# One wide VectorE operation for the mask, the sign and the last minimum of a softmax row

**Profiler page.** The page is one execution under the profiler, slowest core; times in us unless marked ns, Lnnn a source line. Parts: engine busy times, 40 slices in busy tenths (PEclk is TensorE's granted clock), DMA queues, the critical chain, the costliest instruction groups (busy, mean ns, idle before and its releaser), DMA issues. The chain is left out here.

```text
span 2239.5 us, 50457 instructions
## 1 busy us (share of the span) xinstructions
PE 2086.5 (93%) x14448; PEld 1907.3 (85%) x14448; DVE 1730.7 (77%) x4804; ACT 1359.7 (61%) x3239; POOL 1101.4 (49%) x1080
## 2 busy tenths in 40 slices
PE   6849999999999999999999999999999999999868
PEld 6848888898888888888888888888888898888668
DVE  7857778777777787788777777787887777777666
ACT  6725666666656656666656666666666666666444
POOL 4445555545544555555445444555555445544133
PEclk9969999999999999999999999999999999999879
DMA  5562111111213111111212111111221111111054
GB/s 185 198 209 74 45 40 42 39 42 47 78 37 86 47 47 42 46 41 42 74 51 69 42 47 47 47 47 42 83 81 39 39 47 43 38 41 47 10 175 156
DMA packets 107735, 148.41 MB, mean 66 GB/s; under 512 B 10752, under 2 KB 71936, under 8 KB 106752
## 3 DMA queue, kind: packets, MB, share of 16 engines
q1 hardware_dynamic: 104768, 136.88, 21.7%
q10 hardware_dynamic: 2880, 10.49, 1.4%
HBM read 76.02 MB, written 20.97 MB: 43 GB/s over the span
## 5 line engine op out<-in xcount | busy, mean ns | idle before, releaser
L1024 ACT ACTIVATE probs<-ps_s,neg_max 128x512 f32<-128x512 f32 (+3 forms) x768 | 442.3, 579 | 431.9 <-DVE neg_max L1144 431.7
L1151 DVE TENSOR_TENSOR pt_lo<-ps_t,pt_hi 128x512 fp32r<-128x512 f32 (+3 forms) x768 | 425.1, 553 | 353.8 <-ACT pt_hi L1031 345.5
L956 POOL TENSOR_TENSOR qk_lo<-qk_raw,qk_hi 128x512 fp32r<-128x512 f32 x256 | 328.3, 1293 | 504.3 <-ACT qk_hi L1008 504.3
L1031 ACT ACTIVATE pt_hi<-ps_t 128x512 fp32r<-128x512 f32 (+3 forms) x768 | 374.2, 492 | 244.5 <-PE ps_t L1308 244.0
L1308 PE MATMUL ps_t<-idn,probs 128*128 128x128 f32 x2304 | 383.2, 277 | 32.7 <-ACT probs L1024 28.1
L1308 PEld LDWEIGHTS ps_t<-idn,probs 128*128 128x128 f32 x2304 | 266.4, 140 | 86.4 <-ACT probs L1024 59.0
L1138 DVE TENSOR_REDUCE part_max<-ps_s 128x1 f32<-128x512 f32 (+3 forms) x640 | 334.3, 522 | 0.5 <-PE ps_s L1298 0.4
L1298 PE MATMUL ps_s<-qk_hi 128*128 128x512 f32 (+3 forms) x768 | 304.3, 396 | 9.0 <-issue 7.7
L1319 PE MATMUL ps_c<-pt_hi,v_hi 128*128 128x512 f32 (+3 forms) x776 | 272.4, 351 | 28.5 <-DVE pt_lo L1151 28.5
L1319 PE MATMUL ps_c<-pt_lo,v_hi 128*128 128x512 f32 (+3 forms) x776 | 270.5, 349 | 0.0
L1319 PE MATMUL ps_c<-pt_hi,v_lo 128*128 128x512 f32 (+3 forms) x776 | 270.3, 348 | 0.0
(11 more groups left out here) (120 smaller groups left out, 5688.5 us busy)
## 6 DMA issues: line engine op xcount, KB each, us to landing
qk_raw<-rot SPq DMA_DIRECT2D x256, 128.0 KB, 2.3
qk_raw<-qk_raw SPq DMA_DIRECT2D x128, 128.0 KB, 2.2
raw_q<-in_L_attn_Wq_dram SPq DMA_DIRECT2D x34, 256.0 KB, 2.6
raw_k<-in_L_attn_Wk_dram SPq DMA_DIRECT2D x34, 256.0 KB, 2.5
raw_v<-in_L_attn_Wv_dram SPq DMA_DIRECT2D x33, 256.0 KB, 2.6
raw_o<-in_L_attn_Wo_dram SPq DMA_DIRECT2D x32, 256.0 KB, 2.7
x<-x SPq DMA_DIRECT2D x16, 512.0 KB, 3.8
ffn_x_in<-in_L_attn_x_dram ACTq DMA_DIRECT2D x10, 512.0 KB, 4.3
```

The source lines that it names most:

```text
L956: pool.tensor_tensor(qk_lo[:, kind, h, toks], qk_raw[:, kind, h, toks], f(qk_hi[:, kind, h, toks]), ALU.subtract).then_inc(qk_lo_done, 1)
L1024: act.activation(probs[:, s % 2, CH * c:CH * c + k], ps_s[:, ci % 3, 0:k], ACT.Exp, bias=neg_max[:, s % 4:s % 4 + 1], accum_out=den[:, h, ...
L1031: act.activation(pt_hi[i // 4][:, 4 * c:4 * c + k // P, P * (i % 4):P * (i % 4) + P], ps_t[:, ci % 2, 0:k].rearrange("p (j q) -> p j q", q ...
L1151: dve.tensor_tensor(pt_lo[i // 4][:, at[0], at[1]], ps_t[:, ci % 2, 0:k].rearrange("p (j q) -> p j q", q=P), f(pt_hi[i // 4][:, at[0], at[ ...
```

**Starting point.**

| | before |
|---|---|
| time, median of 3 runs | 2241.18 us (2240.47 to 2242.33) |
| span of the profiled execution | 2239.5 us |
| TensorE matmul busy | 2086.5 us, 93% |
| VectorE busy | 1730.7 us, 77% |
| ScalarE busy | 1359.7 us, 61% |
| GpSimd busy | 1101.4 us, 49% |
| mean granted TensorE clock | 0.979 |

**Task.**

```python
q, k, v = (split_heads(layernorm(x) @ W) for W in (Wq, Wk, Wv))
q, k = rope(q), rope(k)
scores = einsum('bhqd,bhkd->bhqk', q, k) / sqrt(128)
scores = where(triu(ones((s, s), bool), k=1), -1e30, scores)
attn = softmax(scores)
x = x + merge_heads(einsum('bhqk,bhkd->bhqd', attn, v)) @ Wo
```

**Modification.** The additive mask becomes 512 columns wide, with zeros ahead of the triangle. For a row's last chunk of k columns, one operation adds the last k columns of that mask, multiplies by -1, writes the result over the scores and takes its minimum, which is the negative maximum. A row with two chunks first reduces its first chunk to a negated maximum, and the wide operation goes on from that number. The last chunk's exponential takes a scale of -1.

```diff
-        msk = sb("msk", [P, P])
+        msk = sb("msk", [P, CH])
-        part_max = sb("part_max", [P, 2, 4])
+        neg_part = sb("neg_part", [P, 2])
...
                     act.activation(probs[:, s % 2, CH * c:CH * c + k], ps_s[:, ci % 3, 0:k], ACT.Exp,
-                                   bias=neg_max[:, s % 4:s % 4 + 1],
+                                   bias=neg_max[:, s % 4:s % 4 + 1], scale=-1.0 if c == len(chunks(s)) - 1 else 1.0,
                                    accum_out=den[:, h, i, c:c + 1]).then_inc(exp_done, 1)
...
             def part_maxima(n, s, which):
-                i = s % NT
                 ci, c, k = chunks(s)[which]
-                at = which
                 dve.wait_ge(scored, NCHUNK * n + ci + 1)
-                if c == i // 4:
-                    dve.sem_inc(dve_own, 1)
-                    own = ps_s[:, ci % 3, k - P:k]
-                    dve.tensor_tensor_reduce(own, own, msk[:, :], 1.0, -3e38, ALU.add, ALU.max,
-                                             part_max[:, s % 2, at:at + 1]).then_inc(part_done, 1)
-                    at += 1
-                    k -= P
-                if k:
-                    dve.tensor_reduce(part_max[:, s % 2, at:at + 1], ps_s[:, ci % 3, 0:k], AX.X, ALU.max)\
-                       .then_inc(part_done, 1)
-                    at += 1
-                if c == i // 4:
-                    dve.wait_ge(part_done, parts[STEPS] * n + parts[s] + at)
-                    dve.tensor_reduce(neg_max[:, s % 4:s % 4 + 1], part_max[:, s % 2, 0:at], AX.X, ALU.max,
-                                      negate=True).then_inc(max_done, 1)
+                own = ps_s[:, ci % 3, 0:k]
+                if which < len(chunks(s)) - 1:
+                    dve.tensor_reduce(neg_part[:, s % 2:s % 2 + 1], own, AX.X, ALU.max, negate=True).then_inc(part_done, 1)
+                    return
+                smallest = 3e38
+                if which:
+                    dve.wait_ge(part_done, NT * n + parts[s])
+                    smallest = neg_part[:, s % 2:s % 2 + 1]
+                dve.sem_inc(dve_own, 1)
+                dve.tensor_tensor_reduce(own, own, msk[:, CH - k:CH], -1.0, smallest, ALU.add, ALU.min,
+                                         neg_max[:, s % 4:s % 4 + 1]).then_inc(max_done, 1)
```

More of the change, by code:

```diff
@@ L1116, in products @@
                 dve.tensor_tensor(prod_b[:, idx % 2], pair, cs[:, t, ::-1], ALU.mult).then_inc(prod_done, 1)
-            parts = [0]
-            for s in range(STEPS):
-                i = s % NT
-                parts.append(parts[-1] + (1 if i == 0 else 2 if i <= 4 else 3))
+            parts = [sum(len(chunks(r)) - 1 for r in range(s + 1)) for s in range(STEPS)]
             def part_maxima(n, s, which):
-                i = s % NT
                 ci, c, k = chunks(s)[which]
-                at = which
                 dve.wait_ge(scored, NCHUNK * n + ci + 1)
-                if c == i // 4:
-                    dve.sem_inc(dve_own, 1)
-                    own = ps_s[:, ci % 3, k - P:k]
-                    dve.tensor_tensor_reduce(own, own, msk[:, :], 1.0, -3e38, ALU.add, ALU.max,
-                                             part_max[:, s % 2, at:at + 1]).then_inc(part_done, 1)
-                    at += 1
-                    k -= P
-                if k:
-                    dve.tensor_reduce(part_max[:, s % 2, at:at + 1], ps_s[:, ci % 3, 0:k], AX.X, ALU.max)\
-                       .then_inc(part_done, 1)
-                    at += 1
-                if c == i // 4:
-                    dve.wait_ge(part_done, parts[STEPS] * n + parts[s] + at)
-                    dve.tensor_reduce(neg_max[:, s % 4:s % 4 + 1], part_max[:, s % 2, 0:at], AX.X, ALU.max,
-                                      negate=True).then_inc(max_done, 1)
+                own = ps_s[:, ci % 3, 0:k]
[9 more added lines that the diff above has]
+                                         neg_max[:, s % 4:s % 4 + 1]).then_inc(max_done, 1)
             def pt_low(n, s, ci, c, k):
@@ L1425, in constants @@
         "rope": np.ascontiguousarray(np.concatenate([table, table]), dtype=np.float32),
-        "mask": np.triu(np.full((P, P), NEG, np.float32), 1),
+        "mask": np.concatenate([np.zeros((P, CH - P), np.float32), np.triu(np.full((P, P), NEG, np.float32), 1)], axis=1),
         "ident": np.eye(P, dtype=np.float32),
```

**Estimate beforehand.** TensorE was taken to bound the attention stage, with short waits behind VectorE. Some 12 us from waits for the exponentials and some 10 us from those for the low parts led to 2219 us, range 2202 to 2238.

**After the run.** Faster: a run takes 1.7% less time than it did.

| | before | after |
|---|---|---|
| time, median | 2241.76 us (2240.47 to 2242.83, 4 runs) | 2204.06 us (2203.11 to 2206.04, 4 runs) |
| span of the profiled execution | 2239.5 us | 2202.7 us (its time 2204.53 us) |
| TensorE matmul busy | 2086.5 us | 2066.3 us, 94% |
| VectorE busy | 1730.7 us | 1655.0 us, 75% |
| mean granted TensorE clock | 0.979 | 0.981 |

The kernel became faster: the ratio is 0.9832 (95% interval 0.9818 to 0.9846), or 37.7 us. The forecast had been 2219 us, a gain of 22 us, with a range of 2202 to 2238; the result lies inside it, 2 us from its lower bound.

What follows compares the result with a forecast made beforehand.

Steps and rivals of the forecast that it cites:

- the mechanism: Attention stage: TensorE profits only where it waits, its named waits standing behind VectorE; faster by over 0.2% given 0.79.
- the reduce's slope: VectorE: a reduce costs 286 ns at 128 columns, 677 ns at 512; wide operation estimated at 700, 565, 430, 290 ns.
- a running minimum as an operand: Wide operation on VectorE: the operand may take back some 50 ns of the saving.
- The fear that the operation would run at half the reduce's pace: Wide operation writing 512 columns to PSUM: half pace beyond 128 columns, 1.1 us, kernel about 2252 us; slower given 0.08.
- What a row saves: Each row's way from scores to exponential: 0.2 us shorter; VectorE about 0.26 us a row shorter.
- idle time of VectorE: VectorE's queue: the rest of the 135 us saved becomes idle time, no gain for TensorE.
- the exponentials: TensorE's 68 waits for the exponentials, 28.1 us: shortened by at most 0.2 us each, some 12 us.
- the low parts of the probabilities: TensorE's 32 waits for the low parts, 28.5 us, 0.9 us each: could lose a third, some 10 us.
- the 135 us of the forecast: VectorE: 390 us of operations removed, about 254 us added, so some 135 us shorter.

**Why the prediction was right, and where its sum was short.**

**The cause.** The kernel gained 37.7 us, because the masks and maxima of each row (one block of 128 query rows of one head, sixteen for a pair of heads) became shorter on VectorE, and TensorE, which bounds the attention stage, had waited for VectorE's work at a few places of each pair. With the new form in rows 1, 2, 3, 4, 5, 8 and 15 alone the kernel kept the whole gain (ratio 0.9836 to the kernel before, against 0.9832 with all sixteen rows); in the other nine rows alone it changed nothing that could be measured (0.9994). Both kernels relieve VectorE alike, by 41 us of busy time, so it is the place of the saving that counts and not its amount. The way to the gain is double. The row's own exponential starts sooner, and VectorE's later work in the queue starts sooner. With most of the freed queue time filled by a reduce whose result is never read, and the exponential left early, 69% of the gain stayed (ratio 0.9884). So about two thirds, or somewhat less, come with the earlier exponential, and the rest needs the freed queue; what the freed queue would give without the earlier exponential was not run.

**How good the forecast was.** It had the direction and the mechanism (TensorE gains only where it waits for VectorE). It had 22 us where 37.7 us were measured, and the result lies 2 us from the lower bound of its range of 2202 to 2238 us: the width of the range took it in, not the sum.

**The cost of the wide operation: right.** The forecast took it from the reduce's slope, as 700, 565, 430 and 290 ns for 512 to 128 columns. The trace shows 695, 562 and 427 ns for 512, 384 and 256 columns. For a running minimum as an operand it added some 50 ns, a guess that no row before could show; the trace after has 56 ns at 512 columns. The fear that the operation would run at half the reduce's pace, and take 1.1 us, did not come true.

The Trainium skill, "Vector Engine (DVE) Microarchitecture Reference", section 5.2, gives built-in operations 1.0417 ns per column and about 75 ns of fixed cost after queue overlap. The trace agrees for this custom operation: from its start to the next start on VectorE are 0.35, 0.48 and 0.61 us at 256, 384 and 512 columns.

**What a row saves: only the smaller half was priced.** The forecast gave a row 0.2 us, on the way from scores to exponential, and spoke of the rest as idle time of VectorE. In one pair's row 1, which has one chunk (a row's scores come in one or two chunks of at most 512 columns), the exponential's way did become 0.19 us shorter, but VectorE's next operation came 0.39 us sooner, since the final reduce of the parts no longer stands between. In rows with two chunks it was 0.13 to 0.14 us and some 0.20 us (medians over the pairs, in rows that no other wait follows). That queue time was not idle everywhere. Over rows 1 to 3 it added up, in part through ScalarE, until VectorE's products for the second q fill (a projection for the next pair) ended 0.97 us sooner, counted from row 1's mask, and TensorE's first k fill, which had waited up to 0.6 us for them, hardly waited any more.

**TensorE's waits: one term right, one too large, one missing.** The forecast summed the matmul rows alone. For the exponentials it expected 12 us, and the row fell from 28.1 to 15.5 us, by 12.6. For the low parts of the probabilities it expected 10 us, and the row fell from 28.5 to 23.3 us, by 5.2. It named both waits as those between 600 and 1600 us; they are rows of the whole execution, and inside that stretch they were 11.4 and 14.3 us. What it left out stands in the weight loads' rows: 13.4 us of waiting for the products, which fell to 0.2 us, and 9.0 us ahead of transposes that the profile gives to no releaser, which fell to 2.6 us. Of these 9.0 us, 6.4 us stood at row 8, once in nearly every pair, and all of that went. The matmuls still in flight hide such waits in a busy TensorE: its idle time fell by 16.6 us in all, and the busy time of the same 14448 matmuls by 20.2 us.

In the weight loads' rows the waits for the exponentials, for the context (ahead of the products with v), for the products of the q fill and ahead of row 8's transposes fell from 115.2 to 77.3 us, by 37.9 us, beside a measured gain of 37.7 us. The context wait among them (33.8 us, then 29.8) is the forecast's wait for the low parts once more: they are the same 32 places, where TensorE waits for both, and in the trace before the low part ended 0.60 us after the context's at each of them. The sum of the forecast, 22 us, was short because the matmul rows show only a part of the waits.

The Trainium skill, "Perfetto Trace Analysis", section "Identifying the Most-Contended Engine", says that matmul busy time is no good measure of TensorE's headroom because the instructions are pipelined, and to look at the weight loads' busy share (beside the share of peak arithmetic) instead. This trace agrees: for a gain of 1.7% matmul busy moved from 93% to 94%, weight loads from 85% to 87% of the span.

**VectorE's busy time** fell by 75.7 us and not by the 135 us of the forecast. The operations taken out lasted 390 us, as forecast; those put in lasted 267 us and not 254, since the running minimum had been left out of that sum. Another 13 us is the small sum of the denominators, which grew from 654 to 855 ns . The rest is overlap: added up over all its instructions VectorE's durations fell by 107 us, and busy time counts durations that overlap only once.

**What is not explained.** Why the sum of the denominators grew is open. The granted clock hardly moved (0.979 to 0.981), and little of the gain can be its doing: one run of the kernel before had a clock of 0.982 and took 2240.27 us, and two runs of the kernel after at 0.982 took 2203.11 and 2203.58 us.

**What to carry to other kernels.**

When TensorE is the bound, read its waits from the weight loads as well as from the matmuls, and list the few places of an iteration where they occur: here a saving elsewhere on the feeding engine was worth nothing (ratio 0.9994). Price a removed operation twice, by how much sooner its result is there and by how much sooner its engine takes up the next work; the second can be the larger (0.39 against 0.19 us here), and adds up over rows until an idle moment or a wait takes it.

**What the runs showed of the hardware that was not expected.**

Small operations that need each other's results do not overlap in the queue as others do. In row 1, with two blocks of 128 columns, the mask operation lasted 0.30 us and VectorE's next operation started after 0.21 us. The reduce behind it lasted 0.28 us, but the final reduce, which needs its result, started only after 0.32 us. Together the mask, the reduce and the final reduce held VectorE for 0.74 us, and one operation over the same columns held it for 0.35 us.

The running minimum, one number per partition as an operand, costs 55 to 60 ns at each of the four widths from 128 to 512 columns (350 ns against 291 ns at 128, 751 ns against 695 ns at 512).
